# A gated cross-attention block: the waits and the order around the rows of maxima

## The diff under test

The transpose and the rows get semaphores of their own (`rows_done`, `rows_made`) in place of turns of `max_done` and `max_taken`; the last reduction of a unit adds 3 to `max_taken`, so a unit still has 15 turns. The wait for the rows moves from the first score product to `begin`, ahead of the unit's first maxima product; the wait for `kx_ones` stays in one unit of the four in a turn of the loop, and once ahead of the first unit. In each run of six pairs the last pair is swapped: scores first, then the maxima product. At the start of the kernel the first unit's transpose moves ahead of the projection `v_project(1, 0)`, its rows are made between the reductions numbered 0 and 1, and the third product waits for them. The parts left out only renumber turns in the last unit.

```diff
--- before.py
+++ after.py
@@ -35,14 +35,14 @@
 RUNS = KT // RUN
 LAST_RUN = 4
 LAST_RUNS = KT // LAST_RUN
-DEN, NEXT_ROWS, LATER = 6, 13, 10
+DEN, LATER, ROWS_BANK = 6, 10, 1
 PV_ALL = RUNS * (NU - 2) + 2 * LAST_RUNS
 FIRST_EXP = 3
 FIRST_NORM = 3
 UM = NCH * HP
 AHEAD = 3
 RING = UM + 3
-RING0 = UM + AHEAD + 3
+RING0 = UM + AHEAD
 TAIL = 10
 NB = 3
 FT = F // 128
@@ -186,7 +186,8 @@
         blank_ready, ident_ready, rows_ready, heads_ready = map(sem, ("blank_ready", "ident_ready", "rows_ready", "heads_ready"))
         scores_done, exp_done, pv_done = map(sem, ("scores_done", "exp_done", "pv_done"))
         max_done, max_taken = map(sem, ("max_done", "max_taken"))
-        nm_step = sem("nm_step")
+        nm_step, rows_made = map(sem, ("nm_step", "rows_made"))
+        rows_done = sem("rows_done")
         o_saved, o_norm_ready = map(sem, ("o_saved", "o_norm_ready"))
         ln_step, tanh_ready = map(sem, ("ln_step", "tanh_ready"))
         wo_done, x1_ready = map(sem, ("wo_done", "x1_ready"))
...
@@ -715,13 +716,13 @@
                                         ALU.subtract).then_inc(nm_step, 1)
                 dve.wait_ge(nm_step, 3 * v + 3)
 
-            def max_rows(turn, bank, par, h, turns=1):
-
-                dve.wait_ge(max_done, turn + 1)
+            def max_rows(v, bank, par, h):
+
+                dve.wait_ge(rows_done, v + 1)
                 dst = qx[MR:KR, par, 2 * h:2 * h + 2, :].rearrange("r g (p c) -> r (g p) c", p=2)
                 full = [2 * HP, HP, PC]
                 nc.vector.tensor_tensor(dst, bc(max_ps[0:2 * HP, bank, 0:PC].unsqueeze(1), full),
-                                        bc(pair_mask[:, :].unsqueeze(2), full), ALU.mult).then_inc(max_taken, turns)
+                                        bc(pair_mask[:, :].unsqueeze(2), full), ALU.mult).then_inc(rows_made, 1)
 
             def invert(u, h, turn, bank):
 
@@ -767,10 +768,9 @@
                 take_max(n, n % 3, n, first=True)
             negate_max(0, UM)
             take_max(UM, 0, 0)
+            max_rows(0, 2, 0, 0)
             take_max(UM + 1, 1, 1)
-            max_rows(UM + 2, 2, 0, 0)
-            for n in range(2, AHEAD):
-                take_max(UM + 1 + n, (1 + n) % 3, n, turns=3 if n == AHEAD - 1 else 1)
+            take_max(UM + 2, 2, 2)
 
             def attention(i, par, h):
 
@@ -782,8 +782,8 @@
                     take_max(ring(u, n - 2), (n - 2) % 3, n)
                 negate_max(u + 1, ring(u, LATER))
                 for n in range(AHEAD):
-                    take_max(ring(u, LATER + n), (LATER + n) % 3, n)
-                max_rows(ring(u, NEXT_ROWS), NEXT_ROWS % 3, *ahead(i, par, h, 1)[1:], turns=2)
+                    take_max(ring(u, LATER + n), (LATER + n) % 3, n, turns=3 if n == AHEAD - 1 else 1)
+                max_rows(u + 1, ROWS_BANK, *ahead(i, par, h, 1)[1:])
 
             def last_but_one(u):
 
@@ -793,7 +793,7 @@
                 for n in range(LAST_RUN + 1, TAIL):
                     take_max(ring(u, n), n % 3, AHEAD + n - 1)
                 negate_max(u + 1, ring(u, TAIL))
-                max_rows(ring(u, TAIL), TAIL % 3, 1, 1)
+                max_rows(u + 1, ROWS_BANK, 1, 1)
 
             with dve.Fori(0, B // 2 - 1) as i:
                 attention(i, 0, 0)
...
@@ -938,11 +938,14 @@
                                             wv_sb[:, :], start=True, stop=True)
                 last.then_inc(v_done, 1)
 
-            def scores(i, par, h, t, rows=0):
-
-                if t == 0:
-                    pe.wait_ge(max_taken, rows)
-                    pe.wait_ge(kx_ones, 2 * par + h + 1)
+            def begin(i, par, h):
+
+                pe.wait_ge(rows_made, unit(i, par, h) + 1)
+                if par == 0 and h == 1:
+                    pe.wait_ge(kx_ones, 4)
+
+            def scores(i, par, h, t):
+
                 pe.wait_ge(exp_done, KT * unit(i, par, h) + t + FIRST_EXP - 2)
                 m = 128 if t < KT - 1 else LAST
                 for g in range(2):
@@ -986,12 +989,12 @@
                                                 start=(t == 0), stop=(t == KT - 1), skip_group_check=True)
                 last.then_inc(pv_done, 1)
 
-            def transpose_max(v, turn, bank, turns=1):
+            def transpose_max(v, turn, bank):
                 pe.wait_ge(nm_step, 3 * (v + 1))
                 next_bank(turn)
                 nc.tensor.matmul(max_ps[0:2 * HP, bank, 0:PC],
                                  neg_max_parts[:, :, :].bitcast(f32).rearrange("t a p -> t (a p)"),
-                                 ident[0:PC, 0:PC], start=True, stop=True).then_inc(max_done, turns)
+                                 ident[0:PC, 0:PC], start=True, stop=True).then_inc(rows_done, 1)
 
             def denominators(u, h, turn, bank):
                 pe.wait_ge(o_saved, u + 2)
@@ -1072,21 +1075,25 @@
                     k_project(1, 1, (n - 7) // 2, score_ps[:, (n - 7) // 2, :])
             max_scores(0, 0, 1, 0, UM, 0)
             max_scores(0, 0, 1, 1, UM + 1, 1)
+            transpose_max(0, UM + 2, 2)
             pe.wait_ge(v_saved, NCH)
             v_project(1, 0)
-            transpose_max(0, UM + 2, 2)
-            for n in range(2, AHEAD):
-                max_scores(0, 0, 1, n, UM + 1 + n, (1 + n) % 3, turns=3 if n == AHEAD - 1 else 1)
+            pe.wait_ge(rows_made, 1)
+            max_scores(0, 0, 1, 2, UM + 2, 2)
+            pe.wait_ge(kx_ones, 1)
             pe.wait_ge(k_saved, 4 * NCH)
             pe.wait_ge(consts, 1)
 
-            def attention(i, par, h, rows, job=project):
+            def attention(i, par, h, job=project):
 
                 u = unit(i, par, h)
                 u1, u2 = ahead(i, par, h, 1), ahead(i, par, h, 2)
-                for t in range(RUN):
+                begin(i, par, h)
+                for t in range(RUN - 1):
                     max_scores(*u1, AHEAD + t, ring(u, t), t % 3)
-                    scores(i, par, h, t, rows)
+                    scores(i, par, h, t)
+                scores(i, par, h, RUN - 1)
+                max_scores(*u1, AHEAD + RUN - 1, ring(u, RUN - 1), (RUN - 1) % 3)
                 job(i, par, h, 0)
                 denominators(u - 1, 1 - h, ring(u, DEN), DEN % 3)
                 attend(i, par, h, 0)
@@ -1094,11 +1101,13 @@
                 for n in range(RUN + AHEAD, UM):
                     max_scores(*u1, n, ring(u, n - 2), (n - 2) % 3)
                     scores(i, par, h, n - AHEAD)
-                for n in range(AHEAD):
+                for n in range(AHEAD - 1):
                     max_scores(*u2, n, ring(u, LATER + n), (LATER + n) % 3)
                     scores(i, par, h, KT - AHEAD + n)
+                scores(i, par, h, KT - 1)
+                max_scores(*u2, AHEAD - 1, ring(u, LATER + AHEAD - 1), (LATER + AHEAD - 1) % 3, turns=3)
                 job(i, par, h, 2)
-                transpose_max(u + 1, ring(u, NEXT_ROWS), NEXT_ROWS % 3, turns=2)
+                transpose_max(u + 1, ring(u, LATER + AHEAD), ROWS_BANK)
                 attend(i, par, h, 1)
 
             def project_out(r, normalised):
@@ -1119,22 +1128,20 @@
                                             start=True, stop=True)
                 last.then_inc(xT_done, 1)
 
-            def rows_of(i, par, h):
-
-                return ring(unit(i, par, h) - 1, NEXT_ROWS + 1)
-
             with pe.Fori(0, B // 2 - 1) as i:
                 for par in range(2):
                     for h in range(2):
-                        attention(i, par, h, rows_of(i, par, h))
-            attention(3, 0, 0, rows_of(3, 0, 0), last_values)
+                        attention(i, par, h)
+            attention(3, 0, 0, last_values)
             pe.wait_ge(v_saved, NCH * B)
             pe.wait_ge(wo_loaded, 16)
-            attention(3, 0, 1, rows_of(3, 0, 1), project_row)
+            attention(3, 0, 1, project_row)
 
             def last_scores(h, first, end):
                 for t in range(first, end):
-                    scores(3, 1, h, t, rows_of(3, 1, 0) if h == 0 else ring(NU - 2, TAIL) + 1)
+                    if t == 0:
+                        begin(3, 1, h)
+                    scores(3, 1, h, t)
 
             def last_max(n, turn):
                 max_scores(3, 1, 1, n, ring(NU - 2, turn), turn % 3)
@@ -1157,12 +1164,12 @@
                 last_scores(0, t, t + 1)
             last_scores(0, 9, 11)
             attend(3, 1, 0, 1, LAST_RUN)
-            transpose_max(NU - 1, ring(NU - 2, TAIL), TAIL % 3)
+            transpose_max(NU - 1, ring(NU - 2, TAIL), ROWS_BANK)
             last_scores(0, 11, KT)
             last_scores(1, 0, 3)
             attend(3, 1, 0, 2, LAST_RUN)
             last_scores(1, 3, 6)
-            denominators(NU - 2, 0, ring(NU - 2, TAIL + 1), (TAIL + 1) % 3)
+            denominators(NU - 2, 0, ring(NU - 2, TAIL), (TAIL + 1) % 3)
             last_scores(1, 6, 7)
             attend(3, 1, 1, 0, LAST_RUN)
             last_scores(1, 7, 11)
...
```

(12 more changed lines are left out.)

## The program it belongs to

```python
def reference(x, ctx, g_xattn, g_ffn, w_q, w_k, w_v, w_o, gate_w, gate_up_w, down_w):
    # x (8, 56, 128), ctx (8, 1500, 128), 16 heads of 8, 8 experts, top 2
    y = layernorm(x)
    q, k, v = heads(y @ w_q.T), heads(ctx @ w_k.T), heads(ctx @ w_v.T)
    attn = softmax(einsum('bqhd,bkhd->bhqk', q, k) * 8 ** -0.5)
    x = x + tanh(g_xattn[0]) * (einsum('bhqk,bkhd->bqhd', attn, v).reshape(8, 56, 128) @ w_o.T)
    y = layernorm(x)
    probs = softmax(y @ gate_w.T)
    combine = top 2 of probs, divided by their sum, spread over the 8 experts
    gate, up = split(einsum('th,efh->etf', y, gate_up_w))
    out = einsum('eth,te->th', einsum('etf,ehf->eth', up * gelu(gate), down_w), combine)
    return x + tanh(g_ffn[0]) * out
```

## Baseline

| | us |
|---|---|
| median of 3 runs | 289.96 |
| lowest, highest | 289.75, 289.96 |
| the profiled execution's own time | 289.38 |
| its span | 287.6 |
| TensorE matmul, busy | 275.9 (96%) |
| TensorE weight load, busy | 222.6 (77%) |
| VectorE, busy | 214.9 (75%) |
| ScalarE, busy | 181.9 (63%) |
| GpSimd, busy | 97.5 (34%) |

### Profiler output for the unedited kernel

How to read it: one execution, slowest core, us unless ns; L and a number is a source line. 1 busy time by engine, 2 the same in 40 slices (tenths; PEclk the granted TensorE clock), 3 DMA queues, 4 the chain that set the end, 5 groups by cost and what they waited for, 6 DMA issues and landing times.

```text
span 287.6 us, 8051 instructions
## 1 busy us (share of the span) xinstructions
PE 275.9 (96%) x2826; PEld 222.6 (77%) x2826; DVE 214.9 (75%) x420; ACT 181.9 (63%) x370; POOL 97.5 (34%) x113
## 2 busy tenths in 40 slices
PE   7988999999999999999999998999889999999994
PEld 3465878878878888887887887987688788888862
DVE  5678797797877977979679788797256988877761
ACT  2636776687677776777668666566518778775400
POOL 4598732332062043033233201032600755454200
PEclk9999999999999999999999999999999999999999
DMA  7397945943971990892695499100000000000001
GB/s 252 100 206 194 223 107 167 244 132 102 239 203 17 267 252 1 225 236 76 157 233 147 88 219 309 38 0 2 2 2 0 1 2 0 0 1 0 0 0 32
DMA packets 9924, 32.19 MB, mean 112 GB/s; under 512 B 2576, under 2 KB 3088, under 8 KB 9904
## 3 DMA queue, kind: packets, MB, share of 16 engines
q1 hardware_dynamic: 9472, 31.60, 43.1%
q10 hardware_dynamic: 432, 0.33, 0.3%
HBM read 13.26 MB, written 0.23 MB: 47 GB/s over the span
## 4 chain that ended last, share of the span: by engine, by line
PE 87%; DVE 7%; DMA 2%; ACT 1%; issue 1%; POOL 1%; SPq 0%; DVEq 0%; ACTq 0%
PE max_ps L969 16%; PE score_ps L949 14%; PE o_ps L983 14%; PE misc_ps L937 8%; PE misc_ps L931 5%; PE score_ps L1194 3%; PE score_ps L1196 3%; PE score_ps L1195 3%; DVE part_max L704 2%; PE o_ps L1194 2%; PE o_ps L1280 2%; PE o_ps L1195 2%; PE o_ps L1196 2%; PE max_ps L992 2%; PE misc_ps L1107 1%; PE max_ps L999 1%
## 5 line engine op out<-in xcount | busy, mean ns | idle before, releaser
L704 DVE TENSOR_REDUCE part_max<-max_ps 112x1 f32<-112x512 f32 (+1 forms) x192 | 117.3, 670 | 33.4 <-PE max_ps L969 31.5
L515 ACT ACTIVATE probs<-score_ps 128x448 f32<-128x448 f32 x192 | 92.0, 545 | 16.0 <-PE score_ps L949 15.9
L969 PE MATMUL max_ps<-kx,qx 96*112 96x512 f32 (+1 forms) x192 | 81.9, 432 | 2.2 <-DVE part_max L704 1.1
L949 PEld LDWEIGHTS score_ps<-qx,kx 104*128 104x128 f32 (+1 forms) x384 | 69.1, 188 | 10.7 <-issue 2.1
L949 PE MATMUL score_ps<-qx,kx 104*128 104x224 f32 (+1 forms) x384 | 73.7, 276 | 0.6 <-DVE qx L723 0.4
L983 PE MATMUL o_ps<-probs,v_sb 128*32 128x112 f32 (+1 forms) x1536 | 44.5, 261 | 0.6 <-ACT probs L515 0.6
L969 PEld LDWEIGHTS max_ps<-kx,qx 96*112 96x112 f32 x192 | 33.6, 176 | 8.7 <-issue 4.9
L983 PEld LDWEIGHTS o_ps<-probs,v_sb 128*32 128x32 f32 (+1 forms) x1536 | 36.4, 110 | 3.1 <-ACT probs L515 0.8
L366 POOL TENSOR_TENSOR k_low<-k_full,k_high 128x512 fp32r<-128x512 f32 (+1 forms) x21 | 26.2, 1252 | 30.7 <-ACT k_full L498 30.4
L399 POOL TENSOR_TENSOR o_norm<-o_sb,inv_den 128x112 f32 (+1 forms) x15 | 6.3, 423 | 75.8 <-DVE inv_den L730 75.8
L510 ACT ACTIVATE v_sb<-misc_ps 128x512 f32<-128x512 f32 x24 | 14.4, 601 | 27.4 <-PE misc_ps L937 27.4
(11 more groups left out here) (177 smaller groups left out, 369.0 us busy)
## 6 DMA issues: line engine op xcount, KB each, us to landing
kx<-k_high SPq DMA_DIRECT2D x60, 187.5 KB, 5.2
kx<-k_low SPq DMA_DIRECT2D x30, 187.5 KB, 5.1
ctx_sb<-in_ctxT SPq DMA_DIRECT2D x7, 750.0 KB, 5.7
gu_sb<-in_guT SPq DMA_DIRECT2D x8, 512.0 KB, 5.5
dn_sb<-in_dnT SPq DMA_DIRECT2D x8, 256.0 KB, 5.3
ctx_sb<-in_ctxT SPq DMA_DIRECT2D x2, 256.0 KB, 4.3
kx<-k_high SPq DMA_DIRECT2D x4, 123.5 KB, 2.3
kx<-k_high SPq DMA_DIRECT2D x4, 64.0 KB, 2.0
```

The lines of the kernel that those rows point to most:

```text
L515: nc.scalar.activation(probs[:, (KT * h + t) % 8, :], score_ps[:, t % 3, 0:SC // 2], ACT.Exp, scale=SCALE).then_inc(exp_done, 1)
L704: nc.vector.reduce_max(part_max[:, p, c:c + 1], max_ps[0:PC, bank, 0:size], AX.X).then_inc(max_taken, turns)
L949: last = nc.tensor.matmul(score_ps[0:m, t % 3, GC * g:GC * g + GC], kx[0:KR, 2 * par + h, g, 128 * t:128 * t + m], qx[0:KR, par, 2 * h + g ...
L969: nc.tensor.matmul(max_ps[0:PC, bank, 0:size], qx[0:MR, par, 2 * h + p // 2, PC * (p % 2):PC * (p % 2) + PC], kx[0:MR, slot, p // 2, start ...
```

## Measured

New time over old: 1.0074, so slower.

| | before | after |
|---|---|---|
| median of 4 runs, us | 289.86 | 291.85 |
| lowest, highest | 289.50, 289.96 | 291.78, 291.95 |
| span of the profiled execution | 287.6 | 290.2 |
| TensorE matmul busy | 275.9 (96%) | 273.9 (94%) |
| TensorE weight load busy | 222.6 (77%) | 222.1 (77%) |

The changed kernel is slower by 0.7%: 1.0074 times the time before, 95% interval 1.0058 to 1.0089. The granted clock of the profiled execution was 0.997 and that of the other three runs 1.0, with spans of 290.0 to 290.1 us, so the clock isn't the cause.

A forecast was written before the change was run, and what follows sets the result against it. It took TensorE as busy almost without a gap, with an equally long VectorE chain beside it. The sum was 289.96 - 0.85 (start) + 0.4 (units) = 289.5 us, 8 in 10 between 288.3 and 291.0.

The forecast's parts named there:

- VectorE's chain up to the rows is not shortened, and the first maxima product will be 0.30 us later: Boundary between units: VectorE's work up to the rows keeps its length; moving the wait delays TensorE's product about 0.30 us.
- The run ends only 0.0 to 0.1 us later, as the swap puts the scores into the wait for the third reduction; 14 units, likeliest 0.4 us: First run of each unit: swapped scores, some 0.35 us, fill the wait; 0 to 1.4 us lost over 14 units.
- The swap helps: Ends of both runs: scores fill the first's wait; the second saves perhaps 0.1 us, taken back by the rows' wait.
- The start saves 0.85 us: Kernel start: rows made during the projection let the next product follow near 25.9, saving about 0.85 us once.
- The semaphores cost nothing: Whole kernel: the forecast's sum gave the separate semaphores no cost term.
- The strongest way to the other side: Each unit: later product costs 0.3 us less 0.15 us from the swap, giving 291.2 us; no chance of its own.

## Afterwards

### Why the prediction was wrong

**The main cause.** The kernel became slower (291.85 us against 289.86 us) because TensorE now waits for the rows of maxima before it issues a unit's first maxima product, which does not read them. With that wait alone moved behind the product, and everything else of the change kept, the kernel took 287.89 us: the place of the wait costs 3.96 us. The wait stands in 14 units, and 13 of them pay, some 0.30 us each: the first unit's rows were made before its wait came up, and that unit took the same time with either place of the wait. With the last pairs of the runs in their old order the same move was worth 4.07 us (293.72 and 289.65 us). The rest of the change is a gain of about 2 us, which the wait more than eats up.

**How the wait costs.** TensorE's products run in program order, so a wait ahead of one holds back all behind it. The Trainium skill says so in "TensorE: Matmul & The Clock Gate", section "The mechanism": matmuls start and end in strict order, with no reordering. The trace agrees: nothing of the new unit ran in the 0.37 us ahead of the waiting product at 121.63 us. Held back with it is VectorE's next reduction, which began 1.27 us after the start of the rows in place of 0.91 us.

The rows held TensorE up before the change too. In the units of the loop the first product that waits for them was loaded 0.74 us after their start before (there the first score product), after, and in the kernel with the late wait. What the early wait does is to move a maxima product from the front of this gap to behind it. The second maxima product of the unit was loaded 0.96 us after the rows' start before (108.97 less 108.01) and 1.18 us after it with the early wait (122.06 less 120.88):

```profile
108.97 0.18 PEld L969 LDWEIGHTS max_ps<-kx,qx 96*112 96x112 f32 x1
```

With the late wait it is 0.96 us again (119.58 less 118.62). These 0.22 us, the place of one product, stay up to the fourth maxima product. The fifth waits for the second reduction, as three banks are in use, and it comes 0.31 us later with the early wait than with the late one (2.61 and 2.30 us after the rows' start); so do the projection (3.60 and 3.29 us) and the reciprocal. The chain of waits changes with it, here for the window from 108 us on, shares by line, before and then after:

```profile
by line: PE max_ps L969 28.6%; PE o_ps L983 23.4%; PE score_ps L949 21.9%; PE misc_ps L937 15.9%; PE misc_ps L931 6.5%; PE max_ps L992 2.3%; PE max_ps L999 1.7%
```

```profile
by line: DVE part_max L705 23.5%; PE max_ps L972 17.3%; issue 13.7%; PE score_ps L952 9.4%; PE o_ps L986 9.2%; DVE qx L724 9.0%; PE misc_ps L937 7.8%; PE misc_ps L931 5.7%; PE max_ps L1002 1.5%; DVE neg_max_parts L713 1.3%; DVE neg_max L711
```

Before, the profile put the chain on TensorE alone, as a maxima product was under way while the score product behind it waited for the rows. After, it goes from a unit's reductions (`part_max`) through the rows (`qx`) back to TensorE's products, a closed loop over both engines. With the wait behind the product, in the window from 107 us on, the profile has TensorE alone again:

```profile
by line: PE max_ps L972 28.3%; PE o_ps L986 24.9%; PE score_ps L952 23.6%; PE misc_ps L937 16.5%; PE misc_ps L931 6.7%; PE max_ps L995 1.8%; PE max_ps L1002 1.7%
```

**Step by step.**

- *VectorE's chain up to the rows is not shortened, and the first maxima product will be 0.30 us later.* Right in kind: from the reciprocal to the rows it stayed 7.06 us, and the product came 0.36 us later against the rows.
- *The run ends only 0.0 to 0.1 us later, as the swap puts the scores into the wait for the third reduction; 14 units, likeliest 0.4 us.* This is the step that failed. The projection behind the run began 3.34 us after the start of the rows before and 3.60 us after the change: 0.26 us later, and the period grew by 0.238 us, which is over 3 us in all. The swap was credited with hiding nearly all of the product's delay, but it acts only at the end of the run. Of the delay 0.22 us was there by the second maxima product, and the next two followed at the pace of undisturbed ones, 0.44 us apart, which makes nothing up. The later reductions then also held back the fifth maxima product: its load came 0.55 us after the fourth's (123.49 less 122.94), and the swap can't cover that. Behind it TensorE had four score products and the last maxima product, loaded 0.66 us after the fifth, and only then the projection. From the fifth maxima product's load to the projection it took 0.99 us (123.49 to 124.48), and 1.08 us with the old order of the pairs and the same early wait (124.56 to 125.64): the swap hid 0.09 us there, where the prediction needed 0.2 to 0.3 us.
- *The swap helps.* Right. With the old order the kernel took 1.87 us more with the early wait and 1.76 us more with the late one. By the periods it saves 0.112 us a unit with the early wait (11.995 to 11.883) and 0.126 with the late one (11.698 to 11.572). I had hoped for 0.2 to 0.3 us within the first run.
- *The start saves 0.85 us.* Somewhat less. Against the last key projection product the first unit's reciprocal came 0.78 us earlier, 0.11 us of which is the swap (with the old order of the pairs it was 0.67 us); with the old order of transpose and projection put back, 0.55 us of it went away.
- *The semaphores cost nothing.* The sum had no term for them. With the late wait and the old order of the pairs, so that only they and the new start were left, a unit took 0.053 us more than before, 0.7 us in all, and the kernel 289.65 us. This rests on one execution of each kernel. Whether the semaphores, the order of the wait instructions or the counts do this wasn't told apart, and the cause stays open.
- *The strongest way to the other side* was named: the product's delay costs its full 0.3 us less 0.15 us from the swap, 291.2 us. This is the way it went: the early wait cost 0.30 us a unit and the swap gave 0.11 us. What it lacked is the 0.053 us a unit of the item above. The range, up to 291.0 us, didn't reach the 291.85 us.

The growth of the period by 0.238 us splits into 0.053 us for what came with the semaphores, 0.297 us for the early wait (11.995 less 11.698) and 0.112 us less for the swap. These are differences between the four kernels, so their sum has to come out. What they do show is that the parts hardly depend on each other: with the swap in place the early wait costs 0.311 us, and with the late wait the swap gives 0.126 us.

**How to have seen it.** Before the change the first score product of a unit was loaded 0.74 us after the start of the rows, where an undisturbed one follows its maxima product's load by some 0.11 us and this one by 0.35 us. It waited for the rows, so the rows were on the path, and one independent product stood in the gap. Whatever is moved from the front of that wait to behind it costs its own time on TensorE in every unit, here 0.22 us, and more where it makes VectorE's reductions later, which had only 0.30 us of idle time ahead of them.

A busy share would have told nothing. TensorE's fell from 96% to 94% in the slower kernel, and its weight loads stayed at 77%. The Trainium skill warns of the first in "Perfetto Trace Analysis", section "Identifying the Most-Contended Engine": matmul busy time is a poor measure of how near a kernel is to its limit. The next section there, "Optimization Strategy", says to look for the gaps on the engine and what ends them. The list of waits did that here: 12 gaps that the rows ended, 4.4 us.

### What to carry to other kernels

Put a wait just ahead of the first instruction that reads the data, and let an independent instruction of the same engine stand in front of it, above all one that feeds the engine which makes the data. Where two engines wait for each other once in every round, a delay at one point comes back in each round: with the swap in place the first maxima product began 0.45 us later for the early wait (0.75 in place of 0.30 us behind the start of the rows), and the round grew by 0.31 us. When a change bundles a wait, an order and a new start, price each by the period of the steady part and try them apart: here the place of the wait hid a gain of 2 us, and with the wait moved the kernel took 287.89 us.

### What the runs showed that was not expected

- With the wait behind the product, the swap paid as much as with it ahead (0.126 and 0.112 us a unit), though the fifth maxima product is hardly held back there (2.30 us after the start of the rows, 0.45 us behind the fourth). The swap in the second run frees TensorE earlier: the next unit's first maxima product came 0.30 us after the start of the rows, against 0.43 to 0.47 us with the old order. How much of the gain comes from each of the two swaps isn't known, as no kernel had one alone.
- With the semaphores and the waits changed, and a unit's products in the order that they had before, the period was 0.053 us longer in the traces, as much as half of what the swap gave; why, is open.
